# A graph layer's edge loop: the second map of the later pair at the end of the quad

### What is the reference?

```python
h = relu(layernorm(x))                                # 12500 nodes x 160
x1s, x1v = linear(h, attrs)                           # 64 scalars, 32 vectors of 3
weight = silu(edge_length_embedded @ W_fc1) @ W_fc2   # 200000 edges: 10 -> 100 -> 192
gs, gv = x1s[edge_src], x1v[edge_src]
edge_feat = concat(w0*gs*e_s, w3*dot(gv, e_v)/sqrt(3), w1*gs*e_v, w2*gv*e_s)   # 96 + 3*96
agg = segment_sum(edge_feat, edge_dst) / 4            # edge_dst is sorted
out = x + C_S * self_linear(h, attrs) + C_X * linear3(linear2(agg, attrs))
```

### What does the change do?

In the branch of a quad whose word is above zero (a tile of it ends a block), the call `ahead(s, 1)`, which waits for b_free and issues the second map, stands behind the loop over the two pairs. In quads without such a tile it stays between the pairs.

```diff
@@ -914,8 +914,6 @@
                 fetch()
                 with pe.If(word > 0):
                     for h in range(2):
-                        if h:
-                            ahead(s, 1)
                         take(pe, prod_ready)
                         for j in range(2):
                             tile_sum(2 * s + h, j, parity(window))
@@ -924,6 +922,7 @@
                                 with pe.Fori(0, m):
                                     entered(enter(), 2 * s + h, j)
                                 pe.nop()
+                    ahead(s, 1)
                     pe.nop()
                 with pe.Else():
                     q = parity(window)
```

### Where does the old version spend its time?

The page is one execution under the profiler, slowest core; times in us unless marked ns, Lnnn a source line. Parts: engine busy times, 40 slices in busy tenths (PEclk is TensorE's granted clock), DMA queues, the critical chain, the costliest instruction groups (busy, mean ns, idle before and its releaser), DMA issues. The chain is left out here.

```text
span 2254.7 us, 67160 instructions
## 1 busy us (share of the span) xinstructions
PE 2146.6 (95%) x10121; PEld 1484.4 (66%) x10122; DVE 1743.8 (77%) x5505; ACT 1854.4 (82%) x7078; POOL 1583.7 (70%) x1595
## 2 busy tenths in 40 slices
PE   7979999999999999999999999999999999999998
PEld 7956666665666666666666666666666666666665
DVE  8857777777777777877778887787787777878776
ACT  5868888888888888888888888888888888878875
POOL 1057777777777777777777777777777777767763
PEclk9979999999999999999999999999999999999999
DMA  5522222222232233333333333323333233323322
GB/s 183 151 64 69 68 69 69 69 70 71 72 74 73 75 76 74 76 74 76 75 76 75 74 78 78 77 74 77 77 78 76 74 81 75 75 73 77 80 69 57
DMA packets 252917, 176.31 MB, mean 78 GB/s; under 512 B 147965, under 2 KB 223462, under 8 KB 252894
## 3 DMA queue, kind: packets, MB, share of 16 engines
q0 software_dynamic: 75792, 129.45, 21.8%
q1 hardware_dynamic: 147792, 30.28, 6.7%
q10 hardware_dynamic: 29310, 16.31, 2.5%
HBM read 159.80 MB, written 16.05 MB: 78 GB/s over the span
## 5 line engine op out<-in xcount | busy, mean ns | idle before, releaser
L391 POOL DMA_INDIRECT G<-x_table,idx x1568 | 1573.8, 1004 | 579.3 <-issue 378.3
L461 ACT ACTIVATE work<-bank_b,attr 128x96 f32<-128x96 f32 x6272 | 1519.0, 397 | 346.6 <-ACTq L219 331.2
L890 PE MATMUL bank_c<-work 128*128 128x384 f32 x3136 | 1187.9, 499 | 32.8 <-PEq L219 18.7
L890 PEld LDWEIGHTS bank_c<-work 128*128 128x128 f32 x3136 | 547.0, 190 | 345.9 <-issue 163.4
L819 PEld LDWEIGHTS bank_b<-wfc,hid 128*128 128x128 f32 x3148 | 546.5, 191 | 242.3 <-issue 84.7
L819 PE MATMUL bank_b<-wfc,hid 128*128 128x192 f32 x3148 | 647.7, 329 | 26.1 <-PEq L219 26.1
L719 DVE TENSOR_TENSOR work<-work,G 128x256 f32<-128x256 f32 x1568 | 595.0, 421 | 0.0
L713 DVE TENSOR_TENSOR dot<-G,work 128x192 f32<-128x192 f32 x784 | 279.9, 357 | 330.1 <-DVEq L219 281.6
L704 DVE TENSOR_TENSOR work<-iota_f,rel 128x256 f32<-128x256 f32 x785 | 330.2, 421 | 13.6 <-DVEq L219 13.0
L723 DVE TENSOR_REDUCE work<-dot 128x64 f32<-128x192 f32 x784 | 287.1, 366 | 0.0
L714 DVE TENSOR_TENSOR work<-G,work 128x192 f32<-128x192 f32 x784 | 277.8, 354 | 0.0
(11 more groups left out here) (89 smaller groups left out, 659.8 us busy)
## 6 DMA issues: line engine op xcount, KB each, us to landing
G<-x_table,idx POOLq DMA_INDIRECT x1568
lens<-in_len_T SPq DMA_DIRECT2D x396, 20.0 KB
xin<-in_x SPq DMA_DIRECT2D x14, 560.0 KB, 5.5
x_table<-nodes SPq DMA_DIRECT2D x14, 560.0 KB, 3.3
xw<-in_x ACTq DMA_DIRECT2D x98, 80.0 KB
out<-outs ACTq DMA_DIRECT2D x97, 80.0 KB
idx<-in_src_q SPq DMA_DIRECT2D x396, 2.0 KB
attr<-in_attr_q SPq DMA_DIRECT2D x394, 8.0 KB
```

What stands on the lines that cost most here:

```text
L391: pool.indirect_dma_start(out=G[:, n, j, :], out_offset=None, in_=x1, in_offset=bass.IndirectOffsetOnAxis(ap=idx[:, s, h * 2 + j:h * 2 + j ...
L461: op = nc.scalar.activation(wts[:, r, j, c, :], bank_b[h][:, col:col + MID], ACT.Copy, scale=attr[:, s, 2 * h + j, c:c + 1])
L890: op = nc.tensor.matmul(bank_c[:, bass.ds(q, 1), 0:FEAT].rearrange("p o f -> p (o f)"), hot[:, n, j, :], prod[:, n, j].rearrange("p c f -> ...
```

### How long did it take before?

| | |
|---|---|
| median of 3 | 2255.87 us (2252.66 to 2255.99) |
| profiled execution, its span | 2257.04 us, 2254.7 us |
| TensorE matmul (PE) | 2146.6 us, 95% |
| ScalarE (ACT) | 1854.4 us, 82% |
| VectorE (DVE) | 1743.8 us, 77% |
| GpSimd (POOL) | 1583.7 us, 70% |
| granted TensorE clock, mean | 0.992 |

### What happened to the run time?

Run time went up by 1.7%.

The changed kernel takes 2294.53 us (median of 4, 2293.91 to 2294.93) against 2255.93 us for the kernel before in the same comparison: 38.6 us more, a ratio of 1.0172 (95% interval 1.0154 to 1.0189). It is slower, as forecast, but by more than the range held (2246 to 2290).

What follows compares the result with a forecast made beforehand. The prediction took TensorE to bound the edge loop, its weight loads and matmuls following almost without a gap. It summed +36 us (even quads' delay) and -22 us (bank waits gone) to +14 us, 2270 us, range 2246 to 2290.

Steps and rivals of the forecast that it cites:

- The delay of ScalarE in even quads: Even quads with an entry: later second map delays scaling and SiLU, TensorE waits about 0.75 us; 48 quads make +36 us.
- Odd quads lose little: Odd quads with an entry: the successor's first maps (1.1 us) fill the time while the delayed SiLU is awaited.
- The gain of 22 us from waits for the bank: Second maps with the entry in the later pair: 43 waits, up to 0.97 us each, go; about half counted, -22 us.

### Why was the prediction right in direction and wrong in size?

**The cause.** The change is slower by 38.6 us because, in even quads with an entry (a tile in them ends a block of nodes), it hands ScalarE the second map about 1.3 us later (scaling began 6.54 us after the quad's start before, 7.88 after, in one such quad), and the odd quad behind has nothing to fill the time until ScalarE has scaled it and made the next SiLU. TensorE waits there twice: its idle time (medians over the odd quads behind the 50 even ones) rose from 0.13 us to 0.84 or 1.20 before their own second map, with the entry in the first or in the later pair, and from 0.13 to 0.51 at the start of the quad after them. With the second map moved in even quads alone the kernel took 2289.13 us against 2253.75, with odd quads alone 2256.04. When ScalarE's chain was shortened by leaving out one of four scalings, the change cost 18.5 us (2257.11 against 2238.58), and with two left out 5.2 us (2248.47 against 2243.25).

**The delay of ScalarE in even quads: right.** The prediction took 48 such quads at 0.75 us, +36 us. There are 50, and the two traces put 35.2 us on them, 0.70 in each. That the sizes meet so closely is partly luck: at the start of the quad after next the delay had grown by 0.93 us (mean of the 50), and 0.23 of it came back before the next entry, which the prediction did not count. One detail was missed: the prediction let TensorE wait only for the SiLU at the end of the odd quad. In the changed trace it waits first for the bank of the second map, which ScalarE releases, in the middle of that quad (0.84 us idle in the quad looked at), and then for the SiLU (0.51). With one scaling left out it was this wait that kept half of the loss alive: the odd quad's second map came 1.32 and 1.74 us after its first tile sum (medians behind even quads with the entry in the first and the later pair), against 1.08 without a wait, while the start of the next quad was free again.

**Odd quads lose little: right.** The quad behind them starts with the first maps of two quads. Moved in them alone, the second map cost 2.3 us.

**The gain of 22 us from waits for the bank: wrong, and this is the step that failed.** The prediction took the 43 waits of matmuls before second maps (19.4 us of idle time) for waits for the bank in quads with the entry in the later pair, and gave half of 43 x 0.97 us back. At their places these waits did go, as it said, but no time came of it. Three things were wrong.

- By their place, only 18 of them (9.5 us) stood before the second map between the pairs of such an odd quad. Another 24 (9.5 us) stood at the start of the quad after an odd quad with its entry in the *first* pair, and the change does not move those second maps. One of them in the kernel before, with the SiLU that it takes:

```profile
2191.94 0.71 ACT L444 ACTIVATE hid<-bank_a 128x512 f32<-128x512 f32 x1
...
2195.15 0.62 PEld L819 LDWEIGHTS bank_b<-wfc,hid 128*128 128x128 f32 x4 [0.99 <-issue]
```

  The SiLU had ended at 2192.65, 2.50 us earlier, so this is no wait for ScalarE. What TensorE's sequencer (PEldq) ran in this gap are three branches, behind the last tile, at the end of the quad's own branch and at the end of the loop body (count, duration in ns, start):

```profile
L923 PEldq COMPARE_BRANCH  x1: 210/210/210, 2194.1 to 2194.1; - x1
L915 PEldq COMPARE_BRANCH  x1: 169/169/169, 2194.4 to 2194.4; - x1
L250 PEldq COMPARE_BRANCH  x1: 208/208/208, 2194.7 to 2194.7; - x1
```

  In 27 of the 28 odd quads of this kind the same records, with a few register steps and the taking of a semaphore, fill the gap, and no pause between two of them is longer than about 0.1 us. With one and with two scalings left out and the order of before, waits of matmuls before second maps were still counted 27 and 28 times (10.9 and 11.0 us), nearly all of them at this place.
- In the 29 even quads with the entry in the later pair there was hardly a wait for the bank to remove: the second map came 1.23 us after the first pair's start (median), against 1.08 in quads without an entry.
- In the 19 odd ones the quad did get shorter, 6.69 us against 7.08 (medians). But the quad after next then began 0.14 us after the SiLU's end, where it had had 1.33 to spare: the time was handed to the next wait. By the next entry 0.2 us was left of each, 3.8 us in all, and 28 odd quads with the entry in the first pair took 3.6 us back. At the start of the quad after these, TensorE's idle time did fall, from 0.99 to 0.17 us (medians), but it now stands idle before the later pair, where the second map had filled the time until VectorE, late from the output of a block, had its products. Two rows of the changed kernel:

```profile
2228.82 0.36 DVE L723 TENSOR_REDUCE work<-dot 128x64 f32<-128x192 f32 x1
...
2229.66 0.30 PEld L890 LDWEIGHTS bank_c<-work 128*128 128x128 f32 x2 [0.93 <-issue]
```

  The row of the same quad before had 0.46 us of idle time; in both kernels it follows the end of VectorE's reduction by 0.46 to 0.48 us:

```profile
2193.07 0.30 PEld L890 LDWEIGHTS bank_c<-work 128*128 128x128 f32 x2 [0.46 <-issue]
```

With the odd quads alone changed, the matmul waits before second maps fell from 19.4 us to none in the list, and those before tile sums rose from 17.6 to 38.2 us. That is the 22 us of the sum: the idle time went to another place. Without that term the sum would have been +36 us, 2292 us.

### What carries over to other kernels?

Where two engines feed each other round a loop, as here, moving a producer's instruction later costs the time by which the consumer's chain outlasts the producer's next work, at each place by itself: an odd quad behind (3.9 to 4.2 us of TensorE work) lost 0.7 us, an even one (4.9 us) about nothing. A counted wait is worth nothing to a sum until it is known at which place of the program it stands; a line that serves several calls mixes them. And a wait that is removed counts only if the next one behind it does not take the time.

### What did the runs show of the hardware that was not expected?

- TensorE's busy time grew by 20 us (2146.6 to 2166.6) with the same matmuls, so half of a loss of 38.6 us did not appear as idle time: about half of those 20 us are longer records, the rest less overlap between them.
- ScalarE, busy for 82% of the span, gave little when it was relieved: a quarter of its scalings less gave 15.2 us (2253.75 to 2238.58), half of them less 13.2 us (2256.46 to 2243.25). Its waits for semaphores in the edge loop only grew, from 307.2 us to 606.6 and 914.2.
- TensorE stood idle 0.99 us at the start of a quad, although the SiLU that it takes there had ended 2.50 us earlier: its own sequencer was running three branches of 0.21, 0.17 and 0.21 us and some register steps, with no loads left to issue meanwhile. A shorter ScalarE chain did not take these stops away (27 and 28 waits were left).
